# Masked attention with residual and layer norm: one tile instead of two turned by DMA in a unit's last key chunk, GpSimd's second mask half after the row low part, residual and sums placed beside it

### What is the reference?

```python
# x: (6144, 128) f32, adj: (6144, 6144) int32, input: (6144, 128), weight: (128, 128)
anchor_adj = jnp.einsum('md,de,ne->mn', x, weight, input)
scores = jnp.where(adj > 0, anchor_adj, NEG_PAD)
atten = softmax(scores / 0.07, axis=1)
y = x + atten @ input
out = (y - mean(y)) / sqrt(var(y) + 1e-5)      # along each row of 128
```

### Which lines change?

`BY_DMA` becomes a list by chunk: in the last of a unit's four chunks only tile 0 is turned by DMA, and tiles 1 to 3 by TensorE, one block of 128 keys at a time. GpSimd waits for `row_low_ready` ahead of each second mask half. `split_rows_low` moves to the end of VectorE's step; row sums move from step 3 to step 5 of the next unit, and the residual of a group is added in two pairs of tiles, in steps 9 and 13, just ahead of a `split_rows_low`. The store and the normalization of a group move two tiles later.

```diff
-    BY_DMA = 2
-    BY_PE = TILES - BY_DMA
+    BY_DMA = (2, 2, 2, 1)
     BLOCKS = CH // P
-    AT_ONCE = BLOCKS // BY_PE
+    parts, part_of = [], []
+    for C in range(N_TILES):
+        at_once = BLOCKS // (TILES - BY_DMA[C % CHUNKS])
+        for b in range(0, BLOCKS, at_once):
+            part_of += [len(parts)] * at_once
+            parts.append((C, b, at_once, BY_DMA[C % CHUNKS]))
+    starts = {BLOCKS * C + b: n for n, (C, b, _, _) in enumerate(parts)}
...
                 make_mask(2 * n)
+                wait(pool, row_low_ready, n - 5)
                 make_mask(2 * n + 1)
...
-            def turn_p(turn):
+            def turn_p(part):
+                C, first, at_once, D = parts[part]
...
-                for i in range(BY_PE):
-                    for j in range(AT_ONCE):
+                for i in range(TILES - D):
+                    for k in range(at_once):
...
             def product(s):
-                pe.wait_ge(low_ready, s // AT_ONCE + 1)
+                pe.wait_ge(low_ready, part_of[s] + 1)
...
             def split_rows_low(C):
                 U, j = divmod(C, CHUNKS)
+                D = BY_DMA[j]
...
-                    out=rows[1][:, C % ROW_RING], in0=scores[:, U % 2, 0:BY_DMA, j * CH:(j + 1) * CH], scalar=PROB_SHIFT,
-                    in1=rows[0][:, C % ROW_RING], op0=ALU.mult, op1=ALU.subtract).then_inc(row_low_ready, 1)
+                    out=rows[1][:, C % ROW_RING, 0:D], in0=scores[:, U % 2, 0:D, j * CH:(j + 1) * CH], scalar=PROB_SHIFT,
+                    in1=rows[0][:, C % ROW_RING, 0:D], op0=ALU.mult, op1=ALU.subtract).then_inc(row_low_ready, 1)
...
-                if 0 <= t < TURNS and t % AT_ONCE == 0:
-                    split_low(t // AT_ONCE)
-                C, late = divmod(t + 7, 4)
-                if late == 0 and 0 <= C < N_TILES:
-                    split_rows_low(C)
+                if t in starts:
+                    split_low(starts[t])
...
-                    if k == 3:
+                    if k == 5:
                         row_sums(U)
...
-                    if U % THIRDS == THIRDS - 1:
-                        finish(U // THIRDS, k)
+                if g is not None:
+                    if k == 9:
+                        add_residual(g, (0, 1))
+                    if k == 13:
+                        add_residual(g, (2, 3))
+                    if k in (10, 11, 14, 15):
+                        statistics(g, {10: 0, 11: 1, 14: 2, 15: 3}[k])
+                C, late = divmod(t + 7, 4)
+                if late == 0 and 0 <= C < N_TILES:
+                    split_rows_low(C)
```

More of the change, by code:

```diff
@@ L87, in build @@
         mask = sb("mask", [P, 2 * TILES, HALF], bf16)
-        rows = [sb(f"rows_{h}", [P, ROW_RING, BY_DMA, CH], f16) for h in ("high", "low")]
+        rows = [sb(f"rows_{h}", [P, ROW_RING, max(BY_DMA), CH], f16) for h in ("high", "low")]
         pT = [sb(f"pT_{h}", [P, P_RING, TILES, BLOCKS, P], f16) for h in ("high", "low")]
@@ L156, in build @@
         for t in range(FIRST, LAST):
-            turns += [("p", t // AT_ONCE)] * (0 <= t < TURNS and t % AT_ONCE == 0)
+            turns += [("p", starts[t])] if t in starts else []
             turns += [("o", o_at(t))] * (o_at(t) is not None)
@@ L232, in turn_rows @@
                 wait(sp, pv_done, BLOCKS * (C - P_RING + 1))
-                to = [pT[h][:, C % P_RING, 0:BY_DMA].rearrange("p t b q -> p (t b) q") for h in range(2)]
-                of = [rows[h][:, C % ROW_RING].rearrange("p t c -> p (t c)") for h in range(2)]
+                D = BY_DMA[C % CHUNKS]
+                to = [pT[h][:, C % P_RING, 0:D].rearrange("p t b q -> p (t b) q") for h in range(2)]
+                of = [rows[h][:, C % ROW_RING, 0:D].rearrange("p t c -> p (t c)") for h in range(2)]
                 sp.wait_ge(row_high_ready, C + 1)
@@ L253, in _ @@
                     load_x(g + 1)
-                if r == 5 and g >= 2:
+                if r == 7 and g >= 2:
                     store(g - 2)
@@ L314, in _ @@
                     even_rows(g + 1)
-                if r == 0 and g >= 2:
+                if r == 2 and g >= 2:
                     normalize(g - 2)
@@ L371, in turn_k @@
                 last.then_inc(turned, 1)
-            def turn_p(turn):
-                U, k = divmod(turn * AT_ONCE, STEPS)
-                b = take_bank("p", turn)
-                if k == 0:
-                    pe.wait_ge(exp_done, TILES * (U + 1))
-                for i in range(BY_PE):
-                    for j in range(AT_ONCE):
-                        at = (i * AT_ONCE + j) * P
-                        last = nc.tensor.transpose(b[:, at:at + P], scores[:, U % 2, BY_DMA + i, (k + j) * P:(k + j + 1) * P],
-                                                   ident[:])
+            def turn_p(part):
+                C, first, at_once, D = parts[part]
+                U, j = divmod(C, CHUNKS)
+                b = take_bank("p", part)
+                if j == 0 and first == 0:
+                    pe.wait_ge(exp_done, TILES * (U + 1))
+                for i in range(TILES - D):
+                    for k in range(at_once):
+                        at, of = (i * at_once + k) * P, j * CH + (first + k) * P
+                        last = nc.tensor.transpose(b[:, at:at + P], scores[:, U % 2, D + i, of:of + P], ident[:])
                 last.then_inc(turned, 1)
@@ L437, in _ @@
             for t in range(FIRST, LAST):
-                if 0 <= t < TURNS and t % AT_ONCE == 0:
-                    turn_p(t // AT_ONCE)
+                if t in starts:
+                    turn_p(starts[t])
                 if o_at(t) is not None:
@@ L490, in shrinks, with split_high @@
                 nc.scalar.activation(shrink[:, U % 2], fall[:], ACT.Exp).then_inc(shrunk, 1)
[L492 to L497, removed]
+            def split_high(part):
+                C, b, at_once, D = parts[part]
+                act.wait_ge(turned, turn_of["p", part] + 1)
+                wait(act, pv_done, BLOCKS * (C - P_RING) + b + at_once)
+                nc.scalar.activation(pT[0][:, C % P_RING, D:TILES, b:b + at_once].rearrange("p t b q -> p t (b q)"),
+                                     bank("p", part)[:, 0:(TILES - D) * at_once * P].rearrange("p (t c) -> p t c", t=TILES - D),
                                      ACT.Copy, scale=PROB_SHIFT).then_inc(high_ready, 1)
@@ L501, in split_rows_high @@
                 U, j = divmod(C, CHUNKS)
-                act.wait_ge(exp_done, TILES * U + BY_DMA)
+                D = BY_DMA[j]
+                act.wait_ge(exp_done, TILES * U + D)
                 if C >= ROW_RING:
                     rows_are_turned(act, C - ROW_RING)
-                nc.scalar.activation(rows[0][:, C % ROW_RING], scores[:, U % 2, 0:BY_DMA, j * CH:(j + 1) * CH],
+                nc.scalar.activation(rows[0][:, C % ROW_RING, 0:D], scores[:, U % 2, 0:D, j * CH:(j + 1) * CH],
                                      ACT.Copy, scale=PROB_SHIFT).then_inc(row_high_ready, 1)
@@ L523, in _ @@
             for t in range(FIRST, LAST):
-                if 0 <= t < TURNS and t % AT_ONCE == 0:
-                    split_high(t // AT_ONCE)
+                if t in starts:
+                    split_high(starts[t])
                 if t % STEPS == 1 and 1 <= t // STEPS <= UNITS:
@@ L631, in set_fall, with split_low @@
                                                op0=ALU.mult, op1=ALU.subtract).then_inc(fall_ready, 1)
[L633 to L638, removed]
+            def split_low(part):
+                C, b, at_once, D = parts[part]
+                dve.wait_ge(high_ready, part + 1)
+                wait(dve, pv_done, BLOCKS * (C - P_RING) + b + at_once)
+                high, low = (pT[h][:, C % P_RING, D:TILES, b:b + at_once].rearrange("p t b q -> p t (b q)") for h in range(2))
                 nc.vector.scalar_tensor_tensor(
-                    out=low, in0=bank("p", turn)[:, 0:BY_PE * AT_ONCE * P].rearrange("p (t c) -> p t c", t=BY_PE),
+                    out=low, in0=bank("p", part)[:, 0:(TILES - D) * at_once * P].rearrange("p (t c) -> p t c", t=TILES - D),
                     scalar=PROB_SHIFT, in1=high, op0=ALU.mult, op1=ALU.subtract).then_inc(low_ready, 1)
@@ L683, in reciprocal_sums, with add_residual @@
                 marks["rtotal"] = steps.mark(nc.vector.tensor_scalar(rtotal[:], rtotal[:], o_scale[:], None, ALU.mult))
-            def finish(g, k):
-                if k == 9:
+            def add_residual(g, tiles):
+                if tiles[0] == 0:
                     steps.reach(marks["rtotal"])
@@ L689, in finish, with statistics @@
                     dve.wait_ge(merged, THIRDS * (g + 1))
-                if 9 <= k < 9 + TILES:
-                    i = k - 9
+                for i in tiles:
                     nc.vector.scalar_tensor_tensor(out=x_res[:, g % X_RING, i], in0=acc[:, i], scalar=rtotal[:, i:i + 1],
```

(16 more changed lines are left out.)

### What does the profiler show before the change?

One profiled execution on the slowest core, in us unless ns is written; L12 is line 12 of the kernel. 1 busy time (PEld: TensorE's weight loads), 2 busy tenths in 40 slices (PEclk: granted clock), 3 DMA queues, 4 the chain that ended last, 5 costly groups with the idle time before them and its releaser, 6 DMA issues.

```text
span 1015.0 us, 15863 instructions
## 1 busy us (share of the span) xinstructions
PE 933.1 (92%) x4926; PEld 503.6 (50%) x4926; DVE 943.0 (93%) x1641; ACT 648.0 (64%) x827; POOL 781.9 (77%) x699
## 2 busy tenths in 40 slices
PE   3789998998998998999999999899899899899996
PEld 1345554554554554554554455455455455455453
DVE  6898999999999999999999999999999999999985
ACT  2677666665666765765766666676566676576572
POOL 2998787986986986987887788798698698698610
PEclk9999999999999999999999999999999999999999
DMA  9699999997998999899899899899899999989743
GB/s 282 202 226 252 252 266 217 267 262 198 250 270 223 237 262 255 205 255 274 198 262 258 202 262 251 209 266 271 190 261 254 236 237 263 248 216 272 167 95 70
DMA packets 364740, 237.06 MB, mean 234 GB/s; under 512 B 309232, under 2 KB 327792, under 8 KB 364656
## 3 DMA queue, kind: packets, MB, share of 16 engines
q1 hardware_dynamic: 364656, 236.05, 96.8%
HBM read 157.35 MB, written 3.15 MB: 158 GB/s over the span
## 4 chain that ended last, share of the span: by engine, by line
PE 40%; DVE 30%; issue 20%; ACT 4%; POOL 3%; DMA 1%; DVEq 1%; SPq 0%; POOLq 0%; ACTq 0%
DVE scores L614 13%; DVE rows_low L648 6%; PE O L423 6%; PE O L425 6%; PE O L424 6%; PE S L405 5%; PE S L407 5%; PE S L406 5%; PE T L381 5%; ACT pT_high L496 2%; ACT scores L483 2%; DVE acc L663 2%; DVE x_res L692 2%; DVE nbias L624 1%; POOL mask L284 1%
## 5 line engine op out<-in xcount | busy, mean ns | idle before, releaser
L483 ACT ACTIVATE scores<-scores,nbias,e_row 128x2048 f32<-128x2048 f32 x144 | 301.7, 2095 | 207.0 <-DVE nbias L624 206.8
L282 POOL TENSOR_SCALAR mask<-adj_sb 128x1024 bf16<-128x1024 int32 x288 | 324.2, 1126 | 118.3 <-DVE peak L614 55.7
L284 POOL TENSOR_SCALAR mask<-mask 128x1024 bf16<-128x1024 bf16 x288 | 383.9, 1333 | 23.8
L405 PE MATMUL S<-kT,qT_high 128*128 128x512 f16 x576 | 220.4, 383 | 43.1 <-DVE half_peak L614 34.0
L639 DVE SCALAR_TENSOR_TENSOR pT_low<-T,pT_high 128x512 f16<-128x512 f32 x288 | 197.5, 686 | 47.9 <-ACT pT_high L496 41.5
L648 DVE SCALAR_TENSOR_TENSOR rows_low<-scores,rows_high 128x1024 f16<-128x1024 f32 x144 | 224.1, 1557 | 0.0
L406 PE MATMUL S<-kT,qT_high 128*128 128x512 f16 x576 | 219.5, 381 | 0.0
L407 PE MATMUL S<-kT,qT_low 128*128 128x512 f16 x576 | 219.3, 381 | 0.0
L423 PE MATMUL O<-pT_high,v_high 128*128 128x512 f16 x576 | 218.3, 379 | 0.9 <-DVE pT_low L639 0.6
L424 PE MATMUL O<-pT_low,v_high 128*128 128x512 f16 x576 | 218.3, 379 | 0.0
L425 PE MATMUL O<-pT_high,v_low 128*128 128x512 f16 x576 | 218.3, 379 | 0.0
(11 more groups left out here) (77 smaller groups left out, 630.3 us busy)
## 6 DMA issues: line engine op xcount, KB each, us to landing
adj_sb<-in_adj_dram SPq DMA_DIRECT2D x288, 512.0 KB, 4.9
x_res<-in_x_dram SPq DMA_DIRECT2D x12, 256.0 KB, 3.2
out_dram<-o_sb SPq DMA_DIRECT2D x11, 256.0 KB, 3.0
scores<-in_L_gnn_input_dram SPq DMA_DIRECT2D x3, 768.0 KB, 7.9
pT_high<-rows_high SPq DMA_TRANSPOSE x144, 5.8
pT_low<-rows_low SPq DMA_TRANSPOSE x144, 5.5
scores<-in_L_gnn_input_dram SPq DMA_DIRECT2D x1, 512.0 KB, 8.7
scores<-in_L_gnn_input_dram SPq DMA_DIRECT2D x1, 256.0 KB, 6.4
```

The source lines that it names most:

```text
L282: nc.gpsimd.tensor_scalar(half_mask, adj_sb[:, m % ADJ_RING], 1.0, 0.0, ALU.min, ALU.max).then_inc(clamped, 1)
L284: nc.gpsimd.tensor_scalar(half_mask, half_mask, BIG, -BIG, ALU.mult, ALU.add).then_inc(mask_ready, 1)
L405: nc.tensor.matmul(b, qT[0][:, g % 2, rows], kT[:, 0, cols], start=True, stop=False)
L483: nc.scalar.activation(p, p, ACT.Exp, bias=nbias[:, U % 2, i:i + 1], scale=e_row[:, U // THIRDS % 2, i:i + 1], accum_out=sums[:, U % 3, i: ...
```

### How fast was the old version?

| what | value |
|---|---|
| median of 3 executions | 1016.41 us (1016.34 to 1016.76) |
| the profiled execution: its own time, its span | 1016.81 us, 1015.0 us |
| busy PE (TensorE matmuls) | 933.1 us (92%) |
| busy DVE (VectorE) | 943.0 us (93%) |
| busy ACT (ScalarE) | 648.0 us (64%) |
| busy POOL (GpSimd) | 781.9 us (77%) |
| granted TensorE clock | 0.996 of full speed |
| chain that ended last, by engine | PE 40%, DVE 30%, issue 20%, ACT 4%, POOL 3% |
| L648 `rows_low`, 144 times | 224.1 us, mean 1557 ns |
| L639 `pT_low`, 288 times | 197.5 us, mean 686 ns |
| L496 `pT_high`, 288 times | 168.4 us, mean 585 ns |
| L505 `rows_high`, 144 times | 150.7 us, mean 1047 ns |
| DMA transposes, 288 of them | median 5.8 us (high) and 5.5 us (low) from issue to landing |

### Faster or slower?

New time over old: 0.961, so faster.

| | before | after |
|---|---|---|
| median of 4 executions | 1016.38 us | 976.66 us (975.99 to 977.18) |
| ratio, 95% interval | | 0.961 [0.9593, 0.9626] |
| span of the profiled execution | 1015.0 us | 975.3 us |
| busy DVE | 943.0 us | 879.1 us |
| busy POOL | 781.9 us | 709.9 us |

The account below looks back on a forecast made before the run. The prediction took TensorE as the limit in most units, with VectorE also nearly full, and summed 1016.4 + 15.8 for added transposes - 28 for removed bank waits = 1004 us, range 991 to 1022.

Parts of the forecast that it names:

- TensorE is the limit and loses to VectorE's masking: In most units TensorE is the limit; its scores wait 34.0 + 8.2 = 42.2 us for a bank VectorE's masking frees.
- the collisions would mostly go: VectorE's row low parts and residuals mostly stop overlapping GpSimd's masks: about 0.4 us for each of 144 row low parts.
- about two thirds, 28 us, go: Of TensorE's 42.2 us waiting for score banks that VectorE's masking frees, about two thirds, 28 us, was taken as removed.
- the loop of bias, exponential, high part, low part and next masking: This loop, with a merge in it, stays about as long, so not all of the 42.2 us goes.
- four more transposes in each unit cost 15.8 us in full: On TensorE, which has no slack: 0.44 us in each of 36 units, 15.8 us, paid in full.
- the way to the other side: Four single-block turns wait behind ScalarE's 2.1 us exponential, bank waits stay 42 us, transposes paid: 1032 us; chance of slower 0.21.
- GpSimd has a reserve in the ring of masks made ahead: GpSimd idles longer under its wait for the row low part but has the mask ring as a reserve.

### Why the prediction had the direction right and the size wrong

The main cause of the measured gain is that VectorE's operations seldom stand in line with GpSimd's mask operations any more: GpSimd starts the second mask half only when VectorE's low part of the DMA-turned rows (the row low part) is out, and the sums, the residual and the row scales stand ahead of that release. Without the wait the changed kernel takes 1011.85 us instead of 976.66; with the wait, but the row low part ahead of the sums, the row scales and the residual, 1009.81 us. Either half of the arrangement missing costs 33 us or more. In all, VectorE's busy time fell from 943.0 to 879.1 us.

**That TensorE is the limit and loses to VectorE's masking: right.** After the change the chain of waits is 93% TensorE, and no scores matmul waits for VectorE's masking to free its bank in PSUM.

**That the collisions would mostly go, about 0.4 us for each row low part: right in kind, the size too large for the row low part.** The residual's mean fell from 783 to 340 ns, the row low part of 1024 columns from 1557 to 1347 ns, 0.21 us. The 0.4 us came from one collision; over all of them the mean stood only 0.34 us above the 1.22 us of a row low part that is clear of masks. Not all collisions went. In the changed kernel's timelines (GpSimd, then VectorE), a group's normalization is followed by masks with no gap between them, as GpSimd is behind and the wait no longer holds it, and a row low part takes 1.79 us again:

```profile
403.05 3.13 POOL L308 TENSOR_SCALAR o_sb<-x_res,meanvar,rstd 128x128 f32<-128x128 f32 x4
406.15 1.87 POOL L288 TENSOR_SCALAR mask<-adj_sb 128x1024 bf16<-128x1024 int32 x1
...
411.48 1.04 POOL L288 TENSOR_SCALAR mask<-adj_sb 128x1024 bf16<-128x1024 int32 x1
...
411.80 1.79 DVE L656 SCALAR_TENSOR_TENSOR rows_low<-scores,rows_high 128x1024 f16<-128x1024 f32 x1
```

**That of TensorE's 42.2 us of waits for a score bank about two thirds, 28 us, go: this is the step that failed.** With two tiles turned by DMA in every chunk, GpSimd's wait and the new places took 1016.4 - 967.0 = 49.4 us away, more than the whole of the 42.2 us that were taken as the most to be had. Two things were wrong in it.

The first is the 42.2 us themselves. They are idle time between recorded matmuls, and a recorded scores matmul lasts 383 ns (mean), while the chain shows each adding 0.22 us: the first 0.16 us or so of every wait lies under the record of the matmul ahead. From the page and the chain of the kernel before:

```profile
L405 PE MATMUL S<-kT,qT_high 128*128 128x512 f16 x576 | 220.4, 383 | 43.1 <-DVE half_peak L614 34.0
...
488.68 0.22 PE S L405
```

The weight loads, which have short records, show more of it (us in total, times, longest us; then, from the page, a load that rarely waits):

```profile
PEld S L405 <- DVE half_peak L614: 47.3, 56, 1.4
...
PEld S L405 <- DVE peak L614: 13.2, 18, 1.2
...
PEld O L423 <- DVE pT_low L639: 6.6, 22, 0.8
...
L407 PEld LDWEIGHTS S<-kT,qT_low 128*128 128x128 f16 x576 | 56.6, 98 | 68.8 <-issue 1.4
```

For the score banks that is 60.5 us in 74 waits against 42.2 us in 57. It is a little too much, as a load that rarely waits has 68.8 / 576 = 0.12 us of idle time ahead of it too; less 0.12 us for each wait, 51.7 us are left, and the 42.2 us with 0.16 us added for each of their 57 waits give 51.3 us. With the loads' waits for `pT_low`, reckoned in the same way, the estimate of what TensorE lost to VectorE is 55.6 us. A third way agrees: the changed kernel, in which TensorE has almost no such wait, less its 15.8 us of added transposes, is 976.7 - 15.8 = 960.9 us, so the kernel before lost about 55.5 us. For the other kernels with two tiles by DMA in every chunk the same reckoning gives 34.5 us with GpSimd's wait alone, 43.0 us with the new places alone and 4.5 us with both, and the time less that loss is 960 to 963 us in each of the four.

The second is the third of the waits that was kept back for the loop of bias, exponential, high part, low part and next masking. That loop did not hold TensorE up: in the changed kernel VectorE waits 58.8 us for ScalarE's high part (41.5 us before), and none of it reaches TensorE through the score banks.

**That four more transposes in each unit cost 15.8 us in full: right in kind, too dear.** With two tiles by DMA in every chunk the kernel took 967.0 us, so the tile cost 9.7 us; without GpSimd's wait, the step from two tiles to one, from 1003.9 to 1011.9 us, is 7.9 us. With two tiles VectorE still holds TensorE up a little (6.1 us of weight load waits for score banks), and with one it does not. VectorE isn't lighter with one (879.1 us busy against 875.5), so the likely reason is that TensorE, with more work of its own, comes for a bank later; no run tests that.

**That VectorE would be left waiting by the single-block turns and give 1032 us, the way to the other side: did not come.** VectorE's low-part operations on three tiles waited 10.8 us in all for ScalarE, and VectorE had the time.

**That GpSimd has a reserve in the ring of masks made ahead: right.** It now waits 163.0 us for the row low part, and VectorE has no wait for a mask.

With 49.4 us in place of 28, and 9.7 in place of 15.8, the same sum gives 1016.4 + 9.7 - 49.4 = 976.7 us. (Both come from the kernel with two tiles by DMA in every chunk, so the sum splits the result and doesn't prove it.) The mechanism was right; the term for the waits was mis-sized, and its upper bound was taken from a row that understates it.

### What carries over to other kernels?

Where VectorE and GpSimd both work between tiles in SBUF (the on-chip memory that both read and write), put a semaphore so that GpSimd starts when VectorE's SBUF operations of a step are out, and gather the small ones ahead of that release; with two tiles by DMA in every chunk, the wait without the gathering gave 22 us here, the gathering without the wait 12, both 49. A wait on an engine with slack was cheap here, though it guards no data. To size what TensorE loses in waits, read the weight loads' waits, less the gap that a load has when nothing waits, or count matmuls of the same kinds in a window; idle time between recorded matmuls was too small.

### What did the runs show of the hardware?

In these traces a VectorE operation that collides with a GpSimd mask operation does not run slower beside it; it waits for its end, and the other way round. In the kernel with the row low part ahead of the sums, an operation on 4 columns took 1.03 us and ended with the mask operation, against 0.16 us clear of it. In the kernel before, the row low part that began at 465.25 us took 1.63 us: GpSimd's mask operation in hand ended 0.55 us later, at 465.80 us, and 1.08 us of work followed; the next mask operation began at 465.88 us and took 1.90 us instead of 1.05. The mask operation in hand, from the timeline of the kernel before:

```profile
464.76 1.04 POOL L282 TENSOR_SCALAR mask<-adj_sb 128x1024 bf16<-128x1024 int32 x1 [1.36 <-DVE peak L614]
```

The Trainium skill, SBUF — State Buffer, "SBUF: two separate sides", says that the two engines share a pair of SBUF ports under an exclusive lock, held for a whole instruction, and that VectorE takes part in a two-port mode or, against a GpSimd instruction that reads SBUF, with two SBUF inputs; these rows agree, as both VectorE operations have two SBUF inputs and the mask operations read SBUF.

Not every operation is touched. In the same kernel with the row low part first, statistics over 128 columns, with one SBUF input, took 0.28 us while a mask operation ran from 401.04 to 402.08 us (timelines of GpSimd and VectorE):

```profile
401.04 1.04 POOL L288 TENSOR_SCALAR mask<-adj_sb 128x1024 bf16<-128x1024 int32 x1 [0.38 <-DVE half_peak L622]
...
401.28 0.28 DVE L704 BATCH_NORM_STATS2 bn<-x_res 128x6 f32<-128x128 f32 x1
```

The masking itself, with one input in PSUM and one in SBUF, has a mean of 1.27 us before and after, and `pT_low` of 512 columns, also partly from PSUM, 0.69 us. Nor was it the long operations that gained by being moved ahead of the release: from that kernel to the changed one all operations on four columns together fall from 68.4 to 50.1 us and the residuals of 128 columns from 31.7 to 14.4 us, while the long row low parts stay at 141.7 and 145.4 us. A small operation could lose most of a microsecond each time.
